# On-chip ordering in a graph network: block one-hots stored column by column, base slots brought into the rank matmul as two extra rows

## The chip, the cores and the metric

The kernel runs on one core of one Trainium2 chip. The metric is the device time of one execution in microseconds (us), as the median of several runs. The engines are named as in the profile: PE is TensorE's matmul, PEld its weight load, DVE VectorE, ACT ScalarE, POOL GpSimd, SP SyncE, which here issues DMAs alone.

## What is computed

Two graph layers on 12,500 nodes of 256 features and 200,000 edges, each followed by a residual and a layer norm: an attention layer with two heads and a two-step mean-aggregation layer. The reference, cut to its frame:

```python
edge_index = jnp.stack([src, dst])
x = _layernorm(x + _L0_gnn_ref(x, edge_index, ...), axis=-1)   # softmax over the edges of each src
x = _layernorm(x + _L1_gnn_ref(x, edge_index, ...), axis=-1)   # mean over the edges of each dst, twice
```

The edges come sorted by dst but not by src, and the attention layer sums over src. So the kernel orders the edges by the block of 128 nodes that src lies in, before it does anything else.

## The kernel before

The program is a row of blocks that run one after another: constants, `sort_edges` with `window_sort` inside, `project`, the gather pass of the attention layer, its end, and two gather passes of the second layer. The change lies in `window_sort` (L555 to L924) alone.

The 200,000 edges lie as 125 partitions (EP) of 1600 columns. `window_sort` takes them in 32 windows (NW) of 50 columns (WCOLS). For each window it finds for every edge a slot in an order by block (98 blocks, NB), moves the edges to these slots with a matmul, and scatters them to a list in DRAM in quads of four entries, at an address for each quad. Per window w:

- `hot_rows` (DVE, L794): `hot_block`, f16, is 1 where the edge's block is b. It is laid out block by block, [125, 98, 50], so the 98 values of one column lie 50 elements apart. Two windows are held.
- `count` (PE, L719): 50 matmuls with 98 columns each count the blocks in each of the 50 columns. ACT copies them (L685). `total` (PE, L729) sums them.
- `find_state` (DVE, L802 to L822): from the totals the first quad of each block, `first_quad` (L814), which ACT copies as row 64 under the counts (`copy_firsts`, L689), and what the addresses need. `find_address` (L827 to L834): the addresses of the quads.
- `ranks` (PE, L741, L745): five groups (SUBS) of ten columns, each group in two PSUM banks of five columns. One bank is a matmul of `rank_of` with 490 values of `hot_block`, which gives each edge its rank among the edges of its column and block plus a mark of 16384 at its own block, and on top five matmuls of 98 columns that add where the block's edges of this column begin (counts of earlier columns, four times the first quad).
- `slots_of` (DVE, L841): for each group a maximum over the 98 blocks, which picks the marked value. Two PSUM buffers alternate, so a group's matmuls wait for the reduction of two groups before.
- `decode` (DVE, L848 to L856) splits the slot; `place_hots` (L860, L865, L869) builds one-hots of row and column and multiplies in the payload; `place` (PE, L755), 50 matmuls, moves the edges; ACT (`high`, L695) and DVE (`move_out`, L878) turn the result into `moved`; POOL (L653) scatters it with 13 indirect DMAs a window, each window's after the landing of the last one's.

Each engine has its own order written out (`step`), and semaphores tie them. In the step of window w, DVE runs slots_of(w), decode(w), find_state(w+1), place_hots(w), find_address(w+1), move_out(w-1), hot_rows(w+2). PE runs ranks(w+1) groups 0 and 1, place(w), count(w+2), total(w+2), ranks(w+1) groups 2 to 4. SP does nothing in this block.

## Time and profile before

| | us |
|---|---|
| median of 3 runs (lowest, highest) | 8931.54 (8928.81, 8933.06) |
| profiled execution | 8932.06 |
| its span in the trace | 8930.2 |
| PE busy | 6299.0 (71%) |
| DVE busy | 5631.7 (63%) |
| POOL busy | 5513.5 (62%) |
| ACT busy | 2369.5 (27%) |

The span runs from the first to the last instruction of the profiled execution; the time around it is 1.9 us. Busy shares are averages over blocks that have nothing to do with each other. For a change in one block its own stretch has to be read.

### The profile page before, as it was taken

The numbers are of one execution on the slowest core, as the hardware profiler recorded it, in microseconds if no ns is written. First come the engines' busy times: TensorE is split into PE (matmuls) and PEld (weight loads), VectorE is DVE, ScalarE is ACT, GpSimd is POOL, SyncE is SP. The second block draws the span as 40 slices with busy tenths as digits, with TensorE's granted clock in tenths as the row PEclk, the third lists the DMA queues.
The fourth block names the chain that finished last, engine by engine and source line by source line (L and its number), as shares of the span: only waits on it lengthen the run. The fifth ranks groups of instructions, "written<-read, shape, count | busy, mean of one in ns | idle before, by whom it ended". The sixth has DMA issues, their size and how long they took to land. (4 is left out here: it accounts for less than half of the span.)

```text
span 8930.2 us, 130915 instructions
## 1 busy us (share of the span) xinstructions
PE 6299.0 (71%) x27737; PEld 4635.7 (52%) x27737; DVE 5631.7 (63%) x19046; ACT 2369.5 (27%) x8392; POOL 5513.5 (62%) x5670
## 2 busy tenths in 40 slices
PE   4588888678888888888656666666666666666664
PEld 3355555557777777777544444444444444444443
DVE  3655555468888888888855555555555555555556
ACT  0000000168888888888400000000011000000002
POOL 1033333467777777777157777777755777777775
PEclk9999999988888888888878777878788888888887
DMA  0000000333333333333644444444445344333434
GB/s 20 7 1 1 1 1 1 101 97 98 96 96 96 96 96 96 97 96 96 200 131 118 118 119 117 118 117 118 118 153 163 118 118 119 118 118 117 118 118 135
DMA packets 442839, 862.26 MB, mean 97 GB/s; under 512 B 107145, under 2 KB 275506, under 8 KB 442501
## 3 DMA queue, kind: packets, MB, share of 16 engines
q0 software_dynamic: 263072, 684.51, 27.0%
q1 hardware_dynamic: 139726, 136.13, 4.9%
q10 hardware_dynamic: 39703, 38.59, 1.3%
q14 instruction: 306, 2.51, 0.1%
q8 instruction: 32, 0.52, 0.0%
HBM read 765.43 MB, written 93.39 MB: 96 GB/s over the span
## 5 line engine op out<-in xcount | busy, mean ns | idle before, releaser
L1336 POOL DMA_INDIRECT rows_s<-through,wanted_s x3328 | 3150.9, 947 | 1052.2 <-issue 1012.0
L1801 PE MATMUL part_s<-rows_s,onehot_s 128*128 128x257 f32 (+1 forms) x6656 | 2261.2, 498 | 1624.3 <-DMA rows_s<-through,wanted_s 1622.8
L1801 PEld LDWEIGHTS part_s<-rows_s,onehot_s 128*128 128x128 f32 x6656 | 1558.6, 245 | 2247.0 <-issue 1508.6
L1336 POOL DMA_INDIRECT rows<-table,wanted x1760 | 1767.8, 1004 | 666.9 <-issue 503.8
L1831 DVE SCALAR_TENSOR_TENSOR acc<-part_s,share,acc 128x256 f32 x1664 | 805.5, 484 | 855.4 <-PE part_s L1801 825.4
L1834 DVE TENSOR_TENSOR acc<-acc,part_s 128x257 f32 x1664 | 704.7, 423 | 961.3 <-PE part_s L1801 935.6
L1770 ACT ACTIVATE own_T_s<-side_T_s 128x256 f32<-128x256 f32 x196 | 75.3, 384 | 3930.3 <-PE side_T_s L1782 3485.6
L1471 ACT ACTIVATE weighted<-rows,weighted 128x128 f32<-128x128 f32 x3520 | 1076.3, 389 | 14.2
L1818 DVE TENSOR_SCALAR onehot_s<-ramp,spot 128x128 f32<-128x128 f32 x3328 | 1028.3, 309 | 0.0
L1519 PE MATMUL part<-weighted,onehot_g 128*128 128x258 f32 x3520 | 1025.9, 434 | 0.2 <-ACT weighted L1471 0.2
L653 POOL DMA_INDIRECT list<-moved_w,address_w x416 | 454.9, 1093 | 911.1 <-DVE moved_w L878 774.5
L1519 PEld LDWEIGHTS part<-weighted,onehot_g 128*128 128x128 f32 x3520 | 637.5, 207 | 208.9 <-ACT weighted L1471 81.4
L1619 DVE SCALAR_TENSOR_TENSOR acc<-acc,factor,part 128x129 f32 x1760 | 600.9, 344 | 101.2 <-PE part L1519 100.6
L1579 DVE TENSOR_REDUCE top<-scores_t 128x4 f32<-128x1024 f32 x440 | 537.7, 1222 | 165.4 <-issue 116.3
L1459 ACT ACTIVATE scores<-onehot_g,t_edge 128x128 f32<-128x128 f32 x1760 | 558.7, 390 | 263.0 <-DVE onehot_g L1564 262.1
L1509 PE MATMUL scores_t<-ident,scores 128*128 128x128 f32 x3520 | 565.7, 296 | 4.1
L841 DVE TENSOR_REDUCE slot_w<-rank_w 125x10 f32<-125x980 f32 x160 | 185.5, 1175 | 560.6 <-PE rank_w L745 560.6
L1501 PE MATMUL hot_t<-ident,onehot_g 128*128 128x128 f32 x1760 | 311.0, 305 | 292.3 <-DVE onehot_g L1564 251.9
L1536 PEld LDWEIGHTS q_edge<-node,hot_node 128*128 128x128 f32 x3520 | 473.7, 209 | 14.0 <-issue 14.0
L1509 PEld LDWEIGHTS scores_t<-ident,scores 128*128 128x128 f32 x3520 | 437.5, 152 | 72.6 <-ACT scores L1459 68.4
L1536 PE MATMUL q_edge<-node,hot_node 128*128 128x4 f32 x3520 | 464.8, 255 | 1.2 <-DVE power L1637 1.2
L1501 PEld LDWEIGHTS hot_t<-ident,onehot_g 128*128 128x128 f32 x1760 | 224.3, 158 | 439.9 <-issue 403.3
(280 smaller groups left out, 7471.5 us busy)
## 6 DMA issues: line engine op xcount, KB each, us to landing
rows_s<-through,wanted_s POOLq DMA_INDIRECT x3328
rows<-table,wanted POOLq DMA_INDIRECT x1760
own<-table SPq DMA_DIRECT2D x14, 896.0 KB, 9.2
x<-total ACTq DMA_DIRECT2D x14, 896.0 KB, 8.4
through<-through_e ACTq DMA_DIRECT2D x14, 896.0 KB, 4.1
own_in_s<-x SPq DMA_DIRECT2D x98, 128.0 KB
rest<-own_r_s ACTq DMA_DIRECT2D x98, 128.0 KB
rest_m<-rest SPq DMA_DIRECT2D x14, 896.0 KB, 6.9
```

The costliest lines, as they stand in the source:

```text
L1336: pool.indirect_dma_start(out=k.rows[:, at, 0:width], out_offset=None, in_=table[:, :], in_offset=bass.IndirectOffsetOnAxis(ap=k.wanted[:, ...
L1459: last = act.activation(scores[:, 1, c, :], onehot[:, j % 4, c, :], ACT.Copy, scale=t_edge[:, j % 4, c, 1:2])
L1471: last = act.activation(weighted[:, j % 2, c, o:o + HD], k.rows[:, r * GROUP + c, h * HD:(h + 1) * HD], ACT.Copy, scale=weighted[:, j % 2, ...
L1509: last = pe.transpose(scores_t[:, h * GROUP + c, :], scores[:, h, c, :], k.ident[:, :])
L1519: mm = pe.matmul(part[:, (j % 2) * PAIRS + pair, 0:ACC], onehot[:, j % 4, c, :], weighted[:, j % 2, c, :], start=(of_pair == 0), stop=(of_ ...
L1536: mm = pe.matmul(q_edge[:, j % 2, c, :], hot_node[:, j % 2, c, :], node[:, j % 2, c // PAIR, :], start=True, stop=True)
L1579: dve.tensor_reduce(top[:, s, :, 1:PAIRS + 1], scores_t[:, :, :].rearrange("p (h c u) e -> p h c (u e)", h=HEADS, u=PAIR), X, ALU.max)
L1619: dve.scalar_tensor_tensor(mine, mine, factor[:, j % 4, h, c:c + 1], part[:, (j % 2) * PAIRS + c, h * (HD + 1):(h + 1) * (HD + 1)], ALU.mu ...
L1801: pe.matmul(part[:, c, 0:WIDE], onehot[:, j % 4, c, :], k.rows[:, r * GROUP + c, 0:WIDE], start=True, stop=True).then_inc(summed, 1)
L1818: ins = dve.tensor_scalar(onehot[:, j % 4, c, :], k.ramp[:, :], k.spot[:, ds(g * GROUP + c, 1)], None, ALU.is_equal)
L1831: dve.scalar_tensor_tensor(mine, part[:, c, 0:WIDE], k.share[:, ds(blocks[c], 1)], mine, ALU.mult, ALU.add).then_inc(added, 1)
L1834: dve.tensor_tensor(mine, mine, part[:, c, 0:WIDE], ALU.add).then_inc(added, 1)
```

## The change

`hot_block` is stored column by column, [128, 2, 50, 98]: the 98 values of a column are neighbours. `hot_rows` therefore compares one row of numbers, repeated 50 times, with keys of which each is held for 98 elements. The start of each block in each column (the base slot) is no longer added by five small matmuls a bank. One matmul for the whole window (`add_bases`) gives all 50 x 98 bases; ACT and DVE store them as a high part in f16 and the rest (`base_high`, `base_low`); SP writes them to DRAM and reads them back as rows 125 and 126 of `hot_block` (`keep`, `bring`), where `rank_of` has ones for them. A bank of ranks is then one matmul over 490 neighbouring values with 127 rows. The orders change too: PE runs add_bases(w+1), place(w), ranks(w+1) whole, count(w+2), total(w+2). DVE has move_out(w-1) directly after decode, place_hots before find_state, and base_low after find_address. `place` has one PSUM buffer in place of two.

```diff
--- before.py
+++ after.py
-        rank_of = tmp("rank_of", [EP, EP], F16)
+        number_row = tmp("number_row", [EP, NB], F16)
+        later = tmp("later", [P, EP])
+        is_base = tmp("is_base", [P, 1])
+        rank_of = tmp("rank_of", [P, EP], F16)
...
-        hot_block = tmp("hot_block", [EP, 2, NB, WCOLS], F16)
+        hot_block = tmp("hot_block", [P, 2, WCOLS, NB], F16)
+        base_row = tmp("base_row", [WCOLS, 2, 2, NB], F16)
...
-        place_p = c.enter_context(nc.psum_tensor("place_w", [P, 2, 512], F32))
+        base_p = c.enter_context(nc.psum_tensor("base_w", [P, 512], F32))[:, 0:NB]
+        place_p = c.enter_context(nc.psum_tensor("place_w", [P, 512], F32))
...
+            def keep(h):
+                sp.dma_start(k.bases[h].rearrange("a j b -> j a b"), base_row[:, h, :, :]).then_inc(bases_kept, 16)
+
+            def bring(h):
+                sp.dma_start(hot_block[BASE:BASE + BASES, h, :, :], k.bases[h]).then_inc(bases_in, 16)
+
+            for w in range(2):
+                sp.wait_ge(bases_out, w + 1)
+                if w:
+                    sp.wait_ge(bases_in, w * 16)
+                keep(w)
+                sp.wait_ge(bases_kept, w * 16 + 16)
+                bring(w)
...
+                    sp.wait_ge(bases_out, known)
+                    sp.wait_ge(bases_in, kept_before)
+                    keep(h)
+                    sp.wait_ge(bases_kept, kept_now)
+                    sp.wait_ge(ranked, ranks_before)
+                    bring(h)
...
-                    act.wait_ge(ranked, (w - 1) * SUBS)
+                    act.wait_ge(bases, w - 1)
...
+            def base_high(w, h):
+                act.wait_ge(bases, w + 1)
+                if not (isinstance(w, int) and w < 2):
+                    act.wait_ge(bases_kept, (w - 1) * 16)
+                act.activation(base_row[:, h, 0, :], base_p[0:WCOLS, :], ACT.Copy).then_inc(bases_high, 1)
...
                     copy_firsts(w + 1, 1 - h)
+                    base_high(w + 1, 1 - h)
...
-                                     hot_block[:, h, :, j], start=(j == 0), stop=(j == WCOLS - 1))
+                                     hot_block[0:EP, h, j, :], start=(j == 0), stop=(j == WCOLS - 1))
...
-            def ranks(w, h, subs):
-                if subs[0] == 0:
-                    pe.wait_ge(firsts_out, w + 1)
-                for n in subs:
+            def add_bases(w, h):
+                pe.wait_ge(firsts_out, w + 1)
+                if not (isinstance(w, int) and w == 0):
+                    pe.wait_ge(bases_out, w)
+                pe.matmul(base_p[0:WCOLS, :], earlier[0:65, :], counts[0:65, h, :], start=True,
+                          stop=True).then_inc(bases, 1)
+
+            def ranks(w, h):
+                pe.wait_ge(bases_in, w * 16 + 16)
+                for n in range(SUBS):
                     buf = (h * SUBS + n) % 2
                     if not (isinstance(w, int) and w == 0 and n < 2):
                         pe.wait_ge(slots_out, w * SUBS + n - 1)
                     for a in range(SUB // BANK):
                         at = n * SUB + a * BANK
-                        pe.matmul(rank[0:EP, buf, a, 0:BANK * NB].rearrange("p (c b) -> p c b", c=BANK), rank_of[:, :],
-                                  hot_block[:, h, :, at:at + BANK].rearrange("p b c -> p c b"), start=True, stop=False,
-                                  skip_group_check=True)
-                        for c in range(BANK):
-                            last = pe.matmul(rank[0:EP, buf, a, c * NB:(c + 1) * NB],
-                                             earlier[0:65, at + c:at + c + 1].to_broadcast([65, EP]),
-                                             counts[0:65, h, :], start=False, stop=True, skip_group_check=True)
+                        last = pe.matmul(rank[0:EP, buf, a, 0:BANK * NB], rank_of[0:BASE + BASES, :],
+                                         hot_block[0:BASE + BASES, h, at:at + BANK, :].rearrange("p c b -> p (c b)"),
+                                         start=True, stop=True)
                     last.then_inc(ranked, 1)
...
             def place(w, h):
                 pe.wait_ge(hots, w + 1)
-                if not (isinstance(w, int) and w < 2):
-                    pe.wait_ge(moved_out, w - 1)
+                if not (isinstance(w, int) and w == 0):
+                    pe.wait_ge(moved_out, w)
                 for j in range(WCOLS):
-                    last = pe.matmul(place_p[:, h, 0:2 * WC].rearrange("p (a c) -> p a c", a=2), hot_part[:, h, :, j],
+                    last = pe.matmul(place_p[:, 0:2 * WC].rearrange("p (a c) -> p a c", a=2), hot_part[:, h, :, j],
                                      valued[:, h, :, :, j], start=(j == 0), stop=(j == WCOLS - 1))
...
             def step(w, j, i):
                 h = j % 2
                 if more(w, 1):
-                    ranks(w + 1, 1 - h, range(0, 2))
+                    add_bases(w + 1, 1 - h)
                 place(w, h)
+                if more(w, 1):
+                    ranks(w + 1, 1 - h)
                 if more(w, 2):
                     count(w + 2, h)
                     total(w + 2, h)
-                if more(w, 1):
-                    ranks(w + 1, 1 - h, range(2, SUBS))
 
             pe.wait_ge(set_up, 1)
             pe.matmul(total_p[:, 0:NB], s.base[:, 0, :], k.ident[0:NB, 0:NB], start=True, stop=True).then_inc(based, 1)
             count(0, 0)
...
-                dve.tensor_tensor(hot_block[:, h, :, :], numbers[:, 0:NB, :],
-                                  key[:, ds(w * WCOLS, WCOLS)].unsqueeze(1).to_broadcast([EP, NB, WCOLS]),
+                dve.tensor_tensor(hot_block[0:EP, h, :, :], number_row[:, :].unsqueeze(1).to_broadcast([EP, WCOLS, NB]),
+                                  key[:, ds(w * WCOLS, WCOLS)].unsqueeze(2).to_broadcast([EP, WCOLS, NB]),
                                   ALU.is_equal).then_inc(hot, 1)
...
+            def base_low(w, h):
+                dve.wait_ge(bases_high, w + 1)
+                dve.tensor_tensor(base_row[:, h, 1, :], base_p[0:WCOLS, :], base_row[:, h, 0, :],
+                                  ALU.subtract).then_inc(bases_out, 1)
...
             def step(w, j, i):
                 h = j % 2
                 slots_of(w, h)
                 decode(w)
+                if not (isinstance(w, int) and w == 0):
+                    move_out(w - 1, 1 - h)
+                place_hots(w, h)
                 if more(w, 1):
                     find_state(w + 1, j + 1)
-                place_hots(w, h)
                 if more(w, 1):
                     find_address(w + 1, j + 1)
-                if not (isinstance(w, int) and w == 0):
-                    move_out(w - 1, 1 - h)
+                    base_low(w + 1, 1 - h)
                 if more(w, 2):
                     hot_rows(w + 2, h)
...
-            dve.scalar_tensor_tensor(rank_of[:, :], k.ident[0:EP, 0:EP], MARK, s.before[:, :], ALU.mult, ALU.add)
+            dve.tensor_copy(number_row[:, :], k.ramp[0:EP, 0:NB])
+            dve.tensor_scalar(is_base[:, :], k.place[:, 0:1], float(BASE), None, ALU.is_ge)
+            after_all(dve.tensor_scalar(later[:, :], k.ramp[:, 0:EP], k.place[:, 0:1], None, ALU.is_gt))
+            after_all(dve.tensor_scalar(later[:, :], later[:, :], is_base[:, 0:1], None, ALU.add))
+            dve.scalar_tensor_tensor(rank_of[:, :], k.ident[:, 0:EP], MARK, later[:, :], ALU.mult, ALU.add)
...
+        k.bases = [dram(f"bases{h}", (2, WCOLS, NB), F16) for h in range(2)]
...
```

## Rows read from the trace of the kernel before

**Rows 1.** Windows: us; PE, PEld, DVE, ACT, POOL busy; PEclk; DMA share; GB/s.

```profile
300.00:1640.00 1340.00, 1076.71 (x5154) 691.87 (x5154) 738.40 (x946) 27.90 (x97) 439.72 (x401) 1.00 0.01 1
```

**Rows 2.** Waits of the stretch 300 to 1660 us: total, times, longest.

```profile
DVE slot_w L841 <- PE rank_w L745: 560.6, 97, 14.8
```

**Rows 3.** Timeline, 950 to 1010 us: start, us, engine, line, op, tiles, idle before.

```profile
958.91 1.09 PE L741 MATMUL rank_w<-hot_block_w,rank_of_w 125*125 125x490 f16 x1
...
960.30 1.08 PE L741 MATMUL rank_w<-hot_block_w,rank_of_w 125*125 125x490 f16 x1
...
960.54 1.18 DVE L841 TENSOR_REDUCE slot_w<-rank_w 125x10 f32<-125x980 f32 x1 [14.66 <-PE rank_w L745]
...
966.09 1.18 DVE L841 TENSOR_REDUCE slot_w<-rank_w 125x10 f32<-125x980 f32 x1 [1.59 <-PE rank_w L745]
...
968.37 0.26 DVE L802 TENSOR_SCALAR total_i_w<-total_w 128x98 int32<-128x98 f32 x1
...
969.85 0.28 ACT L689 ACTIVATE counts_w<-first_quad_w 1x98 f16<-1x98 f16 x1 [12.61 <-DVE first_quad_w L814]
...
970.26 1.11 PE L741 MATMUL rank_w<-hot_block_w,rank_of_w 125*125 125x490 f16 x1 [4.21 <-ACT counts_w L689]
...
971.22 1.51 DVE L860 TENSOR_TENSOR hot_col_w<-numbers_w,at_col_w 125x2600 f16<-125x2600 f16 x1
...
978.90 1.48 DVE L827 TENSOR_TENSOR jumps_w<-reached_w,jump_w 128x1274 f32<-128x1274 f16 x1
...
979.04 9.99 PE L755 MATMUL place_w<-valued_w,hot_part_w 125*128 125x104 f16 x50 [2.99 <-DVE valued_w L869]
...
982.28 2.71 DVE L794 TENSOR_TENSOR hot_block_w<-numbers_w,key_w 125x4900 f16<-125x4900 f16 x1
...
983.11 2.72 POOL L653 DMA_INDIRECT list<-moved_w,address_w  x1 [23.30 <-DVE moved_w L878]
...
988.96 9.17 PE L719 MATMUL count_w<-hot_block_w,one_column_w 125*50 125x98 f16 x50
...
1001.77 1.18 DVE L841 TENSOR_REDUCE slot_w<-rank_w 125x10 f32<-125x980 f32 x1 [14.60 <-PE rank_w L745]
```

**Rows 4.** Timeline of the last window and the end of the sort.

```profile
1617.26 0.19 DVE L848 CAST slot_i_w<-slot_w 125x50 int32<-125x50 f32 x1
...
1618.27 1.51 DVE L860 TENSOR_TENSOR hot_col_w<-numbers_w,at_col_w 125x2600 f16<-125x2600 f16 x1
...
1626.09 9.99 PE L755 MATMUL place_w<-valued_w,hot_part_w 125*128 125x104 f16 x50 [10.08 <-DVE valued_w L869]
...
1645.86 0.97 POOL L653 DMA_INDIRECT list<-moved_w,address_w  x1 [2.69 <-DMA list<-moved_w,address_w]
...
1661.14 0.97 POOL L653 DMA_INDIRECT list<-moved_w,address_w  x1 [0.30 <-issue]
```

**Rows 5.** Timeline at 176 us: matmuls over neighbouring bf16 columns.

```profile
176.29 1.57 PE L281 MATMUL block_sum<-begun,ones_b 98*128 98x416 bf16 x4 [2.14 <-DVEq L394]
```

**Rows 6.** Instructions grouped by line and shape, DVE: count, busy us, mean ns.

```profile
L827 DVE TENSOR_TENSOR jumps_w<-reached_w,jump_w 128x1274 f32<-128x1274 f16 x32 | 47.4, 1480 | 0.0
...
L818 DVE TENSOR_TENSOR reached_w<-quad_no_w,first_quad_w 128x1274 f16<-128x1274 f16 x32 | 26.1, 817 | 0.0
```

**Rows 7.** Views of one tile: landing of SP's 128 KB own_in_s reads, and of the scatters.

```profile
DMA to landing us min/median/max: 2.0/2.1/4.0
...
DMA to landing us min/median/max: 2.1/3.7/7.9
```

**Rows 8.** Timeline of the gather pass at 3001 us.

```profile
3000.91 0.69 DVE L1570 TENSOR_TENSOR scores<-onehot_g,t_edge 128x512 f32<-128x512 f32 x1
...
3001.04 1.37 POOL L1336 DMA_INDIRECT rows<-table,wanted  x1 [0.30 <-issue]
```

**Rows 9.** Timeline of the first window.

```profile
321.90 0.26 DVE L802 TENSOR_SCALAR total_i_w<-total_w 128x98 int32<-128x98 f32 x1 [8.47 <-PE total_w L729]
...
348.92 0.19 DVE L848 CAST slot_i_w<-slot_w 125x50 int32<-125x50 f32 x1
```

More of the change, by code:

```diff
@@ L615, in window_sort @@
         firsts_out = sem("firsts_out")
+        bases = sem("bases")
+        bases_high = sem("bases_high")
+        bases_out = sem("bases_out")
+        bases_kept = sem("bases_kept")
+        bases_in = sem("bases_in")
         ranked = sem("ranked")
@@ L644, in more, with _ @@
             return not isinstance(w, int) or w + by < NW
+        BASE = EP
+        BASES = 2
+        @block.sync
+        def _(sp):
+            known = sp.alloc_register("window_known")
+            kept_before = sp.alloc_register("window_kept_before")
+            kept_now = sp.alloc_register("window_kept_now")
+            ranks_before = sp.alloc_register("window_ranks_before")
+            def keep(h):
[9 more added lines that the diff above has]
+                bring(w)
+            sp.reg_mov(known, 2)
+            sp.reg_mov(kept_before, 16)
+            sp.reg_mov(kept_now, 32)
+            sp.reg_mov(ranks_before, 0)
+            with sp.Fori(1, NW // 2):
+                for h in range(2):
+                    sp.reg_add(known, known, 1)
+                    sp.reg_add(kept_before, kept_before, 16)
+                    sp.reg_add(kept_now, kept_now, 16)
+                    sp.reg_add(ranks_before, ranks_before, SUBS)
+                    sp.wait_ge(bases_out, known)
[4 more added lines that the diff above has]
+                    bring(h)
         @block.gpsimd
@@ L694, in high @@
                     act.wait_ge(moved_out, w - 1)
-                act.activation(high_part[:, h, :], place_p[:, h, 0:WC], ACT.Identity, bias=pad_bias[:, 0:1],
+                act.activation(high_part[:, h, :], place_p[:, 0:WC], ACT.Identity, bias=pad_bias[:, 0:1],
                                scale=-float(PIECE)).then_inc(high_out, 1)
@@ L708, in _ @@
             copy_firsts(0, 0)
+            base_high(0, 0)
             copy_counts(1, 1)
@@ L773, in _ @@
             total(0, 0)
-            ranks(0, 0, range(0, 2))
+            add_bases(0, 0)
             count(1, 1)
             total(1, 1)
-            ranks(0, 0, range(2, SUBS))
+            ranks(0, 0)
             all_windows(pe, step)
@@ L877, in move_out @@
                     dve.wait_ge(scattered, (w - 1) * (16 * WQUADS))
-                dve.tensor_tensor(moved[:, h, :], high_part[:, h, :], place_p[:, h, WC:2 * WC],
+                dve.tensor_tensor(moved[:, h, :], high_part[:, h, :], place_p[:, WC:2 * WC],
                                   ALU.subtract).then_inc(moved_out, 1)
@@ L922, in _ @@
             find_address(0, 0)
+            base_low(0, 0)
             all_windows(dve, step)
```

## The prediction

> **What bounds the kernel now.** The blocks of this kernel run one after another, so what one of them gives up leaves the total. I first looked at which stretch the change touches. It is the windowed sort, about 308 to 1662 us. The table of windows shows it at a granted clock of 1.00, so TensorE is at its upper level (2.4 GHz), with PE busy 1077 of 1340 us and DVE 738 [rows 1]. Then the waits of that stretch: DVE's slot reductions wait 561 us for the rank matmuls [rows 2]. Then the timeline of one window. The first slot reduction comes at 960.54 and again at 1001.77, so a window takes 41.23 us, and each time DVE has been idle 14.6 us [rows 3].
>
> The loop, with T for the start of decode: DVE decodes, finds the next window's state (first op to ACT's copy 968.37 to 969.85, to PE's start 970.26) and builds the one-hots. Then PE runs place, 979.04 to 988.96 (9.92 us), count, 50 matmuls in 9.17 us, and the last three of the five rank groups, and DVE reduces the last one [rows 3]. Some 28 us of the loop are PE's. Two things in it stand out. A bank of ranks, 490 columns read with a step of 50 elements plus five small matmuls, repeats every 1.39 us (958.91 to 960.30) [rows 3]. And 98 columns of count, also with that step, take 0.183 us, 1.87 ns a column, whereas four 416-column matmuls over neighbouring elements end within 1.57 us, below 0.95 ns a column with the drain [rows 5]. The strided reading costs; how much of it is what rival C doubts.
>
> **The new order, part by part.** PE's order becomes add_bases(w+1), place(w), ranks(w+1), count(w+2), total(w+2). DVE's becomes slots, decode, move_out(w-1), place_hots, find_state, find_address, base_low, hot_rows. I follow one window from T.
>
> (1) Decode to the first one-hot op is 1.01 us, and place_hots to place's start 7.82 us, both from the last window, where no find_state lies between [rows 4]. move_out ahead of it adds about 0.15, my share for one short op of the 3.38 that find_address and move_out take together (978.90 to 982.28) [rows 3]. place_hots ends near T+8.9.
>
> (2) find_state now stands behind place_hots, and PE has add_bases ahead of place. So a new wait arises: place(w) is queued behind a matmul that needs ACT's copy of the next window's first quads. Its price is 1.48 to the copy and 0.41 to PE [rows 3], and 0.2 for the matmul itself. Place starts at T+10.95, where it started at T+11.8 before (979.04, T = 966.09 + 1.18). The reordering alone gains only 0.8 us.
>
> (3) Place is untouched, 9.92 us [rows 3], and ends at T+20.86.
>
> (4) Count's 9.17 us and total leave the loop, since ranks(w+1) now come ahead of them. They have to be done by find_state at T'+8.9 (T' is the next T). Count starts when the ranks end, about T'-1.2, and even at today's 9.17 us it and total end near T'+8.6. It is covered, by little if it gets no faster and by 4 us if its matmuls cost what five small ones do (0.1 each, from the bank's 0.49 below). If this cover fails, the loop pays the excess.
>
> (5) The ranks are ten matmuls of 490 neighbouring columns in place of ten strided ones and fifty small ones. Upper bound for one: the five 98-column matmuls of a bank, 490 columns too, with five weight loads. They take 0.69 with drain, and leave 0.90 of the 1.39 to the strided one, so 0.49 [rows 3]. Lower bound: half of the 416-column pace, 0.2. A group of two is then 0.6 to 1.2 with 0.2 of drain. I take 0.8, nearer to the small matmuls' row than to none. Behind it DVE's five reductions set the pace: 1.18 each, two ready ones overlap a little, and the next group's matmuls run under one of them. I take 5.6 for five. T' = T + 20.86 + 0.8 + 5.6, a window of **27.3 us**, where it was 41.23.
>
> (6) The bases go through DRAM. find_state takes 2.85 (968.37 to 971.22) and find_address 3.23 (the 3.38 without move_out) [rows 3], base_low 0.25 like other small ops on PSUM: it ends at T+15.2. SP then issues two transfers in a row, one that writes 100 pieces of 196 B and one that reads two rows of 9.8 KB, the second only when the first has landed. No row shows such small ones. Nearest are SP's 128 KB reads, 2.0 us least, 2.1 median, 4.0 most from issue to landing. The far end is the scatter's own small pieces, 3.7 median and 7.9 most [rows 7]. A transfer shorter than 2.0 can't be excluded, but gains nothing here. I take 2.2 each and 0.3 for the waits, 4.7, because both come from SP's queue while the DMA engines are nearly idle (share 0.01) [rows 1]. The bases land at T+19.9, and ranks can't start before T+20.86 anyway. **Cover 1.0 us**. The end of 2 x 3.7 + 0.3 gives T+22.9 and sticks out by 2.0. Behind this wait stand ranks, count and total on PE, and DVE's reductions.
>
> (7) hot_rows compares a row of numbers with one key held for 98 elements. Two bounds: 2.71 as now [rows 3], or one element a cycle. The multiply of 1274 mixed-type elements takes 1480 ns, the 16-bit one 817 [rows 6]; the difference of 663 ns over 1274 elements makes 2.55 more for 4900, so 5.3. Below nothing is excluded, as it does the same elements. I take 5.3: it runs T+15.2 to T+20.5, and the first reduction comes at T+21.7, so it costs nothing in the loop, with 1.2 us of cover. The Trainium skill (VectorE: DVE Perf Modes, "What auto-detection actually checks") says that two 16-bit elements a cycle need a step of plus or minus one in every tensor; by it the key's step of zero gives the slow value. With 2.71 the sum would be 2.6 us less, at the start only.
>
> (8) POOL. Its first scatter of a window starts while hot_block is being built, in all windows but the last two, and takes 2.72 [rows 3] where others take 0.97 [rows 4]. It ends 0.84 after DVE's op (982.28 + 2.71, 983.11 + 2.72) [rows 3]. The gather at 3001.04 ends 0.81 after an f32 op of 0.69 in the same way [rows 8]. So POOL is held by DVE ops with two inputs in SBUF. move_out now comes before place_hots: the first scatter is ready at T+2.1 but ends at T+9.7. With twelve more at 1.27 (1645.86 to 1661.14), holds behind jumps and hot_rows (some 5) and 2.7 for landing [rows 4], it is ready for the next at about T+33, T'+5.7, and is held by the next place_hots to T'+8.9 anyway. Slack 3 us. The Trainium skill (Advanced Engine Details and Errata, "Mode Summary") says that GpSimd and the two-port modes of VectorE block each other. The rows show the same for ops with two inputs. Were POOL not held at all, the last scatters would end some 7 us earlier, and the sum be 8492.
>
> **The sum**, against the profiled execution (8932.06 us, span 8930.2; the median of the runs is 8931.54, 0.5 less).
> Start: today find_state of window 0 begins at 321.9 and its T is 348.9 [rows 9]. Ahead of find_state come some small setup ops (+0.8, at 0.2 each), a longer hot_rows (+2.6) and a shorter count (9.17 to 5, -4.2): 321.1. Then find_state, find_address and base_low 6.3, the bases' way 4.7 (count(1) runs under both), 0.8 and 5.6: T = 338.5, so -10.4.
> 31 windows: today 348.9 to 1617.3 is 1268.3 [rows 4, 9]; then 31 x 27.3 = 846.3, so -422.
> End: today the last scatter ends 44.9 after the last T [rows 4]. New: 9.7 + 12 x 1.27 + 2.7, then 12 x 1.27 + 1.0, is 43.8, so -1.1.
> Together -433.5: 8932.1 - 433.5 = **8499 us**. The stages behind are untouched.
>
> **Rivals.** A, the bases come late: at 3.7 us a transfer the window is 29.3, +62 and +3 at the start, 8564. For it: two landings in series, with scatters in flight. Against: the idle engines. B, POOL becomes the bound: 18.9 of its own (13 scatters, landing) plus every DVE op that can hold it makes over 30 if they don't coincide with its waiting. Window 30.1, +87, 8586. Against: the hold by place_hots falls on its wait. C, it doesn't do what it says: the rank matmul's 0.90 is not due to the step. Then a group takes 1.8, PE sets the pace, the window is 20.86 + 9.0 + 0.2 + 1.2 = 31.3, +128, 8627. Against: rows 5. D, slower: the round trip of the bases through DRAM decides. The window grows with it one for one from 5.7 us on, and all is given back when the two transfers take 20 us (window 41.6). At 12 each it is 45.9, about 9095. For it: only far larger or crowded transfers; against: 7.9 us was the longest scatter.
>
> **How the numbers follow.** Forecast (window 26.9 to 27.9) 0.58, A 0.20, B 0.10, C 0.07, D 0.02, and 0.03 for less than 8480 (a rank group of 0.5 and a free POOL). The range runs from 8480 to 8590, leaving out C, D and the outer part of the rest. About 0.2% is what a measurement of this kernel can tell from no change. Faster 0.97, within it 0.01, slower 0.02.
>
> **What would show it.** The distance between first reductions should be 27.3. DVE waits about 1.2 us before each, on the ranks and not the bases' landing (A shows PE waiting for hot_block's DMA). The ranks' 490 columns take under 0.5 each (C: 0.9). hot_block takes 5.3. Place starts 0.2 behind add_bases. POOL's first scatter of a window is some 7 us long and ends 0.8 after place_hots. If POOL has no idle time left, B holds. I am wrong at once if PE's second half, count and total, ends later than find_state begins.

## The result

| | before | after |
|---|---|---|
| median (lowest, highest), us | 8931.12 (8928.81, 8933.06), 4 runs | 8465.4 (8459.35, 8470.24), 4 runs |
| ratio, 95% interval | | 0.9478 [0.9462, 0.9495] |
| profiled execution's span, us | 8930.2 | 8463.2 |
| PE, DVE, POOL busy, us | 6299.0, 5631.7, 5513.5 | 5938.2, 5712.4, 5743.5 |

5.2% faster, 467.0 us in the spans. I had forecast 8499 and a range from 8480 to 8590; the time lies 15 us below it. The span splits like this (before, after, difference), with T the start of decode and "gather" POOL's gathers of the attention layer:

| stretch | before | after | difference |
|---|---|---|---|
| start to T of the first window | 348.92 | 337.28 | -11.6 (forecast -10.4) |
| its 31 windows | 1268.3 | 892.6 | -375.7 (forecast -422) |
| last T to the last scatter's end | 44.9 | 40.4 | -4.4 (forecast -1.1) |
| from there to the first gather | 179.6 | 181.1 | +1.5 |
| first gather to last gather | 2423.1 | 2353.9 | **-69.2 (forecast 0)** |
| the rest | 4665.4 | 4657.9 | -7.5 (forecast 0) |

So the sort gave 42 us less than forecast, and a stage in which no line was changed gave 69 more. The last row took 4661 to 4667 us in the four programs whose gather pass is the long one and 4655 to 4667 in the other eleven; the cause of its 7.5 is not shown.

**The sort.** Windows of the profile over the sort after, in the columns of [rows 1], and what was waited for in it:

```profile
300.00:1260.00 960.00, 614.20 (x3586) 400.08 (x3586) 830.25 (x982) 35.78 (x129) 625.12 (x408) 0.57 0.02 2
```

```profile
DVE slot_w L906 <- PE rank_w L805: 86.6, 32, 7.8
PE rank_w L805 <- DMA hot_block_w<-bases: 27.4, 19, 5.0
```

DVE's 560.6 us of waiting for the ranks [rows 2] are 86.6. The granted clock, 1.00 before, is 0.57: TensorE is mostly at its lower level (1.2 GHz). One undisturbed window, against [rows 3]:

```profile
976.12 0.19 DVE L913 CAST slot_i_w<-slot_w 125x50 int32<-125x50 f32 x1
...
979.76 3.31 POOL L703 DMA_INDIRECT list<-moved_w,address_w  x1 [3.81 <-DMA list<-moved_w,address_w]
...
986.98 0.28 PE L794 MATMUL base_w<-counts_w,earlier_w 65*50 65x98 f16 x1 [8.02 <-ACT counts_w L739]
987.20 10.04 PE L815 MATMUL place_w<-valued_w,hot_part_w 125*128 125x104 f16 x50
...
991.31 5.24 DVE L854 TENSOR_TENSOR hot_block_w<-number_row_w,key_w 125x4900 f16<-125x4900 f16 x1
991.41 0.29 SPq L667 DMA_DIRECT2D bases<-base_row_w  x1
991.92 5.48 POOL L703 DMA_INDIRECT list<-moved_w,address_w  x1 [0.30 <-issue]
993.91 0.22 SPq L670 DMA_DIRECT2D hot_block_w<-bases  x1
997.06 1.81 PE L805 MATMUL rank_w<-hot_block_w,rank_of_w 127*125 127x490 f16 x4
...
998.09 5.87 DVE L906 TENSOR_REDUCE slot_w<-rank_w 125x10 f32<-125x980 f32 x5 [1.54 <-PE rank_w L805]
...
1004.00 0.19 DVE L913 CAST slot_i_w<-slot_w 125x50 int32<-125x50 f32 x1
```

T to place is 11.08 (forecast 10.95), place to the ranks 9.86 (9.92), from there to the first reduction 1.03 (0.8), five reductions with the step to decode 5.91 (5.6): 27.88. A window in which the bases are late:

```profile
464.24 10.04 PE L815 MATMUL place_w<-valued_w,hot_part_w 125*128 125x104 f16 x50
468.38 0.29 SPq L667 DMA_DIRECT2D bases<-base_row_w  x1
474.82 0.22 SPq L670 DMA_DIRECT2D hot_block_w<-bases  x1
479.30 1.89 PE L805 MATMUL rank_w<-hot_block_w,rank_of_w 127*125 127x490 f16 x4 [5.03 <-DMA hot_block_w<-bases]
```

Here the write took 6.4 us from its issue to that of the read, the read 4.5 to the ranks' start, and PE stood 5.0. From the first transfer's issue to the second's it took 1.4 to 6.4 us in the 32 windows, 3.8 on average, longest in the third to thirteenth. I had put 2.2 plus half of 0.3. The mean window is 28.79.

**The gather pass.** POOL's gathers, before and after (duration ns least, median, most; first and last start):

```profile
L1336 POOL DMA_INDIRECT rows<-table,wanted x1760: 940/946/1526, 1841.7 to 4264.8; - x196
```

```profile
L1407 POOL DMA_INDIRECT rows<-table,wanted x1760: 942/946/1435, 1451.4 to 3805.3; - x196
```

The waits of this stretch before show two of DVE for nothing that the profile knows ("issue"), 53 to 61 times with up to 3 us each. They are gone after:

```profile
DVE t_edge L1557 <- issue: 146.9, 61, 3.0
DVE top L1579 <- issue: 116.3, 53, 2.8
```

A loop turn of DVE's program holds eight groups and takes some 44 us; the pair comes once a turn. The timeline of before at one of them, and the windows around it:

```profile
2160.32 0.16 DVE L1667 COPY wanted<-row 128x4 int32 x1
2163.25 0.17 DVE L1557 TENSOR_TENSOR t_edge<-rows,t_low 128x8 f32<-128x8 f32 x1 [2.76 <-issue]
2165.52 1.23 DVE L1579 TENSOR_REDUCE top<-scores_t 128x4 f32<-128x1024 f32 x1 [2.10 <-issue]
```

```profile
2155.00:2160.00 5.00, 4.82 (x33) 3.65 (x32) 4.85 (x24) 4.93 (x19) 3.78 (x5) 1.00 0.35 99
2162.00:2167.00 5.00, 1.26 (x6) 0.59 (x4) 1.65 (x4) 1.27 (x6) 3.78 (x4) 0.85 0.40 107
2167.00:2172.00 5.00, 4.45 (x21) 4.46 (x22) 4.67 (x21) 3.92 (x14) 2.84 (x3) 0.50 0.29 83
```

DVE stands 4.9 us, PE runs dry, and then computes at the lower clock for 5 us and more. Over the whole pass the granted clock is 0.88 before and 1.00 after. What DVE waits for instead, after, is the landing of the gathers (before, then after):

```profile
DVE t_edge L1557 <- DMA rows<-table,wanted: 23.8, 14, 7.3
DVE t_edge L1628 <- DMA rows<-table,wanted: 373.4, 433, 7.3
```

The table of DMA queues names what moved: 306 packets of instructions on one queue before (268 of them between 1842 and 4260 us), 46 after:

```profile
q14 instruction: 306, 2.51, 0.1%
```

```profile
q14 instruction: 46, 0.38, 0.0%
```

**Theory F**: DVE's loop of 298 instructions has to be fetched anew in every turn, depending on where it lies in the instruction stream. The stands come before the loop's first operation (its second instruction) and before its second (its fourth), which would put a boundary of the fetched blocks just behind the loop's start. The change adds 15 instructions to DVE's program ahead of it (in the built programs the loop begins behind 1199 instructions before, 1214 after; what is loaded ahead of them isn't counted). The Trainium skill (Runtime: NRT & Kernel Launch, "Instruction fetch mechanics") states that code comes in blocks of 256 instructions, that two blocks are held, and that a taken branch to a block outside them makes the engine wait for a DMA. By it, 298 instructions that begin at the end of a block touch three blocks and cost a fetch each turn, and touch two if they begin with one. Its two stands a turn, of 2.76 and 2.10 us in the turn shown, and the packets of instructions agree. **Rival G**: a side effect of the sort that ran ahead (a colder TensorE, two more tensors in DRAM).

### The profile page after: what moved, and what is told of

The parts are those of the page before. It is cut to its first block and busy times, and to the rows that moved or that the text cites. A ratio compares the mean times of both kernels' runs of the same rounds, so it can differ in the third digit from the quotient of the medians.

```text
span 8463.2 us, 128148 instructions
## 1 busy us (share of the span) xinstructions
PE 5938.2 (70%) x26169; PEld 4124.4 (49%) x26169; DVE 5712.4 (67%) x19082; ACT 2421.3 (29%) x8424; POOL 5743.5 (68%) x5670
## 5 line engine op out<-in xcount | busy, mean ns | idle before, releaser
L1407 POOL DMA_INDIRECT rows<-table,wanted x1760 | 1819.4, 1034 | 546.3 <-issue 530.3
L703 POOL DMA_INDIRECT list<-moved_w,address_w x416 | 633.0, 1522 | 341.2 <-DVE moved_w L943 154.2
L1590 PEld LDWEIGHTS part<-weighted,onehot_g 128*128 128x128 f32 x3520 | 526.1, 188 | 350.2 <-ACT weighted L1542 182.1
L1580 PE MATMUL scores_t<-ident,scores 128*128 128x128 f32 x3520 | 547.9, 287 | 14.5
L1580 PEld LDWEIGHTS scores_t<-ident,scores 128*128 128x128 f32 x3520 | 371.1, 141 | 187.9 <-DVE scores L1641 113.9
L1607 PEld LDWEIGHTS q_edge<-node,hot_node 128*128 128x128 f32 x3520 | 427.2, 191 | 72.1 <-issue 72.1
L1572 PE MATMUL hot_t<-ident,onehot_g 128*128 128x128 f32 x1760 | 280.5, 282 | 92.0 <-DVE onehot_g L1635 69.7
L815 PE MATMUL place_w<-valued_w,hot_part_w 125*128 125x104 f16 x1600 | 320.5, 377 | 10.2 <-DVE valued_w L934 10.2
L1628 DVE TENSOR_TENSOR t_edge<-rows,t_low 128x8 f32<-128x8 f32 x440 | 73.7, 167 | 374.7 <-DMA rows<-table,wanted 374.4
```

The costliest lines, as they stand in the source:

```text
L703: pool.indirect_dma_start(out=flat, out_offset=bass.IndirectOffsetOnAxis(ap=address[:, j, q:q + 1], axis=0), in_=moved[:, j % 2, q * QUAD: ...
L1407: pool.indirect_dma_start(out=k.rows[:, at, 0:width], out_offset=None, in_=table[:, :], in_offset=bass.IndirectOffsetOnAxis(ap=k.wanted[:, ...
L1580: last = pe.transpose(scores_t[:, h * GROUP + c, :], scores[:, h, c, :], k.ident[:, :])
L1590: mm = pe.matmul(part[:, (j % 2) * PAIRS + pair, 0:ACC], onehot[:, j % 4, c, :], weighted[:, j % 2, c, :], start=(of_pair == 0), stop=(of_ ...
L1607: mm = pe.matmul(q_edge[:, j % 2, c, :], hot_node[:, j % 2, c, :], node[:, j % 2, c // PAIR, :], start=True, stop=True)
```

## The experiments

In each, the ratio is to the kernel before, run on the same chip.

**1. Three instructions more, kernel before.** At the end of window_sort's DVE program:

```diff
             move_out(NW - 1, (NW - 1) % 2)
+            for n in range(3):
+                dve.memset(key[:, n:n + 1], 0.0)
```

> The kernel before, with three one-element memsets added to VectorE's program at the end of the windowed sort (three instructions, 0.2 us in all, while VectorE waits for nothing that anyone needs). Theory F (instruction fetch): in the kernel before, VectorE stands 2.8 us before the first operation and 2.1 us before the third instruction of every turn of the attention layer's gather loop, because the loop's first two or three instructions lie at the end of one block of the instruction stream and the rest reaches two blocks further. Moved by three places the loop begins with a block: both stands vanish, first to last gather takes 2354 us instead of 2423, the instruction packets in that stretch fall from 268 to some 10, and the time is 8931.5 - 69 = 8862. Rival G (the pass got faster because the sort ahead of it left TensorE colder or DRAM laid out differently): three idle instructions change nothing, 8931.

8860.42 us (8859.26 to 8861.99), ratio 0.9923 [0.9906, 0.9939]. The gathers of this run:

```profile
L1338 POOL DMA_INDIRECT rows<-table,wanted x1760: 942/946/1428, 1842.0 to 4201.2; - x196
```

2359.2 us, and 46 packets of instructions; the granted clock of the pass is 0.99. F's time of 8862 holds to 2 us, its 2354 for the pass to 5. G is out, since the sort is untouched.

**2. One instruction more.** The same with `range(1)`.

> The same with one memset in place of three. Theory F: the block's edge lies between the loop's second and fourth instruction as now, and one place further the loop's first instruction or first two are still in the earlier block, so nothing changes: 8931, gather pass 2423, about 268 instruction packets. If the mere fact of an added instruction cured it, this would be 8862 as well. Rival G: 8931.

8928.66 (8924.83 to 8934.64), ratio 0.9999 [0.9989, 1.0008], 306 packets, pass 2423.7. It is the place, not the addition.

**3. 241 instructions more, changed kernel.** The same with `range(241)`.

> The changed kernel, with 241 one-element memsets added to VectorE's program behind its last move_out of the windowed sort, where it has some 16 us to spare under POOL's last scatters. The change itself added 15 instructions to VectorE's program ahead of the loop, and 15 + 241 = 256, which the Trainium skill (Runtime: NRT & Kernel Launch, Instruction fetch mechanics) gives as the size of a block of instructions. Theory F: the loop is back at the place in its block that it had before the change, the gather pass takes 2423 us again, and the time is 8465.4 + 69 = 8534, plus up to 3 if the memsets stick out. Rival G: the sort is that of the changed kernel, so the pass stays at 2354 and the time at 8465 to 8468.

8535.56 (8534.75 to 8547.10), ratio 0.9563 [0.9547, 0.9579].

```profile
L1409 POOL DMA_INDIRECT rows<-table,wanted x1760: 940/946/1522, 1446.8 to 3867.7; - x196
```

2420.9 us, 308 packets: the loss is back, with the new sort ahead of it. With 1 and 2 this shows the cause from both sides. The loop begins behind 1199, 1200 and 1455 instructions in the programs with stands, and behind 1202, 1203 (experiment 8), 1214 and 1226 (experiment 5) in those without. That fits a place that counts modulo 256; a divisor of 256 from 8 on would fit these seven too. How much of the 69 is DVE's standing and how much the lower clock behind it isn't separated: the two went together in every run.

**4. The layout alone**, with hot_rows written for it; small matmuls, orders and SP as before:

```diff
-        hot_block = tmp("hot_block", [EP, 2, NB, WCOLS], F16)
+        hot_block = tmp("hot_block", [EP, 2, WCOLS, NB], F16)
...
-                        pe.matmul(rank[0:EP, buf, a, 0:BANK * NB].rearrange("p (c b) -> p c b", c=BANK), rank_of[:, :],
-                                  hot_block[:, h, :, at:at + BANK].rearrange("p b c -> p c b"), start=True, stop=False,
+                        pe.matmul(rank[0:EP, buf, a, 0:BANK * NB], rank_of[:, :],
+                                  hot_block[:, h, at:at + BANK, :].rearrange("p c b -> p (c b)"), start=True, stop=False,
```

> The kernel before with hot_block stored column by column and nothing else: the small matmuls for the bases, both orders and SP as they were. If the step of 50 elements is what costs (my step 5), count falls from 9.17 us to about 3.7 and a bank from 1.39 to about 0.8, so a window loses 5.5 for count and 3 x 1.3 for the rank groups behind it: 41.2 - 9.5 = 31.7, the start loses about 9, and the time is 8931.5 - 295 - 9 = about 8627, if the gather pass stays at 2423 (VectorE's program grows by one instruction, as in the run before). Rival C (the step costs nothing): the window stays at 41.2 and the longer hot_rows shows only at the start, 8934.

8610.31 (8601.89 to 8612.54), ratio 0.9640 [0.9624, 0.9657]; first T 334.57, windows 31.10, pass 2422.3. Its timeline:

```profile
947.38 3.43 PE L720 MATMUL count_w<-hot_block_w,one_column_w 125*50 125x98 f16 x50
...
951.37 0.42 PE L742 MATMUL rank_w<-hot_block_w,rank_of_w 125*125 125x490 f16 x1
...
951.63 0.44 PE L746 MATMUL rank_w<-counts_w,earlier_w 65*125 65x98 f16 x5
...
951.91 0.39 PE L742 MATMUL rank_w<-hot_block_w,rank_of_w 125*125 125x490 f16 x1
```

The bank before, to compare, from which the prediction's 0.69 and 0.90 come:

```profile
958.91 1.09 PE L741 MATMUL rank_w<-hot_block_w,rank_of_w 125*125 125x490 f16 x1
959.82 0.69 PE L745 MATMUL rank_w<-counts_w,earlier_w 65*125 65x98 f16 x5
```

Count falls from 9.17 to 3.4 us, and a bank from 1.39 to 0.54 (951.37 to 951.91), at a granted clock of 1.00 as before (count's stretch is at 0.67). Rival C is refuted. The layout alone brings 321 of the 467 us, with the stands of the gather pass still there. The other 146 are those 69 and what the rest of the change gains on a window of 31.1.

**5. base_low ahead of find_address**, changed kernel:

```diff
                     find_state(w + 1, j + 1)
+                    base_low(w + 1, 1 - h)
                     find_address(w + 1, j + 1)
-                    base_low(w + 1, 1 - h)
```

> The changed kernel with base_low directly behind find_state, ahead of find_address, on VectorE. So the bases set out for DRAM 3.1 us earlier (988.3 instead of 991.4 in the window 976 to 1004) and are due some 4 us ahead of the end of place, and not 1. Theory A (in the windows of 28.5 to 33 us the ranks wait for the bases, my step 6): PE's 36 us of waits for hot_block's DMA vanish, all windows take the 27.8 of the undisturbed ones, 31 of them 862 instead of 892.6; with 3 us at the start the time is 8465 - 31 - 3 = 8431. Rival B (GpSimd's scatters set the pace of the slow windows): they stay, 892, and the time is 8462 to 8465.

8439.71 (8436.49 to 8453.71), ratio 0.9452 [0.9436, 0.9468]. First T 333.3, windows 27.5 to 28.1 with a mean of 27.85, and no wait for hot_block's DMA on PE, though the first transfer takes 1.4 to 5.4 us. The last T is at 1196.64, 33.2 earlier, as A has it; the whole gained 26, since this pass took 2360.8 and not 2353.9. Once more, beside experiment 10: 8451.72 (8442.04 to 8461.33), ratio 0.9448 [0.9432, 0.9464], windows 27.87 with first transfers of 4.1 us on average, where 3.6 were taken the first time.

> base_low ahead of find_address once more. The changed kernel itself came out at 8465 and, run again, at 8482, with windows of 28.79 and 29.19 us and the first transfer of the bases 3.7 and 4.2 us long on average. If these 17 us are the transfers' latency, this order, which has 4 us of cover, gives windows of 27.85 and 8440 again (within 4) whatever the transfers take this time. If something else differs from load to load, it is off by some 10 to 17 as well.

The windows held. The time is off by 12, but so is the kernel before on this chip (8943.32); the ratios agree.

**6. Keep issued twice** in series, changed kernel (the waits of SP and ACT count by 32):

```diff
                     keep(h)
+                    sp.wait_ge(bases_kept, kept_half)
+                    keep(h)
                     sp.wait_ge(bases_kept, kept_now)
```

> The changed kernel with the bases written to DRAM twice in a row, the second only when the first has landed: the price of lateness, rival D's slope. From the first transfer's issue to the second's it took 1.4 to 6.4 us in the changed kernel, 3.7 on average. If the window grows one for one once the bases are late, a further transfer of 3.7 less the 0.5 to 1 us of cover in the windows that have some gives 28.8 + 3.1 = 31.9, 31 x 3.1 = 96, 8561. If the trip is hidden after all, it stays at 8465.

8554.51 (8548.81 to 8566.48), ratio 0.9575 [0.9559, 0.9591], windows 31.41. PE waits for hot_block's DMA in all 31 windows:

```profile
PE rank_w L812 <- DMA hot_block_w<-bases: 107.7, 31, 8.6
```

Taken window by window, each of the late ones takes about 28.1 us and what the ranks stood behind the end of place, up to 8.6 us; a line through the 29 with over 0.3 of it has a slope of 1.00. So the window does grow one for one: rival D's slope is right, only the price is far from its breakeven.

**7. count and total ahead of the ranks again**, changed kernel:

```diff
                 place(w, h)
-                if more(w, 1):
-                    ranks(w + 1, 1 - h)
                 if more(w, 2):
                     count(w + 2, h)
                     total(w + 2, h)
+                if more(w, 1):
+                    ranks(w + 1, 1 - h)
```

> The changed kernel with count(w+2) and total(w+2) ahead of ranks(w+1) on TensorE again: the part of the new order that takes count off the loop (my step 4), undone. If my step is right, count's 3.4 to 4.3 and total's 0.6 stand between place and the ranks and the window grows by them less the lateness of the bases that they cover (1.0 a window on average): 28.8 + 4.4 - 1.0 = 32.2, 31 x 3.4 = 105, 8570. If something else than TensorE's chain set the window, it would stay below 8500.

8560.78 (8557.67 to 8566.90), ratio 0.9584 [0.9568, 0.9600], windows 31.75. Taking count off the loop is worth 95 us (105 expected); step 4 holds.

**8. Layout and orders without the trip through DRAM.** The kernel of experiment 4 with both new orders and four memsets behind the sort:

```diff
+                place(w, h)
                 if more(w, 1):
-                    ranks(w + 1, 1 - h, range(0, 2))
-                place(w, h)
+                    ranks(w + 1, 1 - h, range(0, SUBS))
                 if more(w, 2):
                     count(w + 2, h)
                     total(w + 2, h)
-                if more(w, 1):
-                    ranks(w + 1, 1 - h, range(2, SUBS))
```

> The kernel before with the new layout and both new orders, but with the five small matmuls a bank for the bases, and no trip through DRAM (and four memsets behind the sort, so that the gather loop lies well: pass 2354). Place then need not wait for find_state and starts near T+9.0, 2 us earlier than in the changed kernel, but a rank group takes 1.0 us at the upper clock and 1.9 at the lower one, where it takes 0.8. At the upper clock the five reductions still set the pace: 9.0 + 9.9 + 1.2 + 5.9 = 26.0, held to 26.5 to 27 by VectorE's own chain. At the lower one the ranks do: 9.0 + 9.9 + 5 x 1.9 + 1.2 = 29.6. I take 28: 335 + 31 x 28 = 1203 for the last T instead of 1230, time 8438 (8390 to 8490). If the trip through DRAM is worth its place in the change, this is slower than 8465; GpSimd with some 27 us a window of its own may set a floor of 27 to 28.

8497.79 (8493.20 to 8498.30), ratio 0.9514 [0.9498, 0.9529]. This is 60 us above the 8438 expected and outside its range: I had taken a window between those of the two clock levels, and it came out at 29.65, the value for the lower one (granted 0.56), where a rank group takes 1.9. So the two extra rows are worth 32 us as built (16 against experiment 9), and 58 in the order of experiment 5.

**9. The changed kernel again**: 8482.23 (8479.55 to 8489.86), ratio 0.9495 [0.9480, 0.9511].

> The changed kernel once more, beside the others. The gather pass took 2353.9 us in its profiled run and 2359 to 2361 in four other kernels whose loop lies well; if that is scatter between executions, it now takes 2354 to 2361, and the time is 8465 within 5.

The pass came as expected (2358.6, 5 above the first profile), the time didn't. Windows 29.19 with a first transfer of 4.2 us on average and the last T 13 us later. So the lateness of the bases differs between loads of the same program (whether with the load or with the chip isn't known), and the 8465 had the shorter transfers. The forecast's range would have been entered by 2 us here.

**10. Keeping TensorE busy.** Matmuls on constants into the free place buffer, ahead of add_bases: 48 of 128 columns in the changed kernel, then on the order of experiment 5 100 of them, then 34 of 512 columns.

```diff
+            def idle_work(w):
+                if not (isinstance(w, int) and w == 0):
+                    pe.wait_ge(moved_out, w)
+                for n in range(34):
+                    pe.matmul(place_p[:, 0:512], ones_h[0:EP, :],
+                              numbers[:, 0:128, :].rearrange("p a c -> p (a c)")[:, 0:512],
+                              start=True, stop=True)
...
+                idle_work(w)
                 if more(w, 1):
                     add_bases(w + 1, 1 - h)
                 place(w, h)
```

> The changed kernel with 48 matmuls of 128 columns on constants, into the free place buffer, ahead of add_bases, where TensorE stands idle for 8 us of each window. Theory: the rank matmuls run at the lower clock level (granted 0.55 to 0.61 in the sort), 0.41 to 0.45 us for 490 columns; kept busy, TensorE gets the upper one, and the two matmuls ahead of the first reduction take 0.4 us less a window, while the five reductions (5.9) and place (10.0, it took that at either level) stay: 31 x 0.4 = 12 us less, 8453. If the reductions were held by the ranks of the lower clock too, 5.9 falls to 5.6 and it is 8444. Rival: the clock doesn't rise, or rises and nothing waits for it, 8465.

> base_low ahead of find_address, as in the run that took all windows to 27.85, and 100 matmuls on constants ahead of add_bases, where 48 left a gap of 5.1 us after which TensorE was back at the lower clock. 100 of 59 ns last 5.9 us and leave 2 us. If the clock now stays at the upper level through place and ranks, the first reduction comes 0.4 to 0.5 us earlier and the windows take 27.4: 8439.7 - 31 x 0.45 = 8426. If GpSimd's 13 scatters and their landing set the 27.85 (its chain is nearly as long), the clock rises and the windows stay: 8440. If the filler runs at the lower clock it takes 10.7 us and delays add_bases by up to 3 us a window: 8530.

> base_low ahead of find_address, and 34 matmuls of 512 columns on constants ahead of add_bases. At the upper clock they take 34 x 0.213 = 7.2 us and leave under 1 us of the 8 that TensorE is idle, where 100 short ones left 2.6 to 2.9, after which place still ran at a granted clock of 0.50. If a gap of that length is what lets the clock fall, place and the ranks now run at 1.00 and the first reduction comes 0.4 us earlier: windows of 27.4, 8426. If GpSimd's chain sets the 27.85, the clock rises and the time stays at 8440. If the filler itself falls to the lower clock it takes 14.5 us, ends 6 to 7 us late, delays place and gives windows of 34: 8630.

48: 8486.67, ratio 0.9499 [0.9483, 0.9514], windows 29.15; against experiment 9's 8482 no gain. 100: 8469.20, above the 8426 and 8440 expected, ratio 0.9478 [0.9462, 0.9494]; most windows 27.8, but five of 33 to 36, in which the filler itself stood 29.1 us in ten waits for "issue" (82 packets on the other instruction queue against 28). 34 wide: 8446.07 (8438.83 to 8450.81), ratio 0.9445 [0.9429, 0.9461], windows 27.79; not told apart from experiment 5, and again not the 8426 of the upper clock. Windows of the last one's profile through one turn: filler, place in three pieces, ranks.

```profile
976.00:983.00 7.00, 6.92 (x33) 2.94 (x30) 6.90 (x7) 0.00 (x0) 5.76 (x4) 1.00 0.01 1
984.00:986.00 2.00, 2.00 (x11) 1.50 (x12) 1.97 (x5) 0.25 (x1) 1.43 (x2) 1.00 0.07 8
986.00:989.00 3.00, 3.00 (x17) 2.15 (x16) 2.93 (x4) 0.00 (x0) 2.39 (x3) 0.72 0.03 4
989.00:993.00 4.00, 4.00 (x23) 2.90 (x21) 4.00 (x1) 0.00 (x0) 4.00 (x1) 0.50 0.06 5
994.00:999.00 5.00, 4.36 (x10) 1.32 (x8) 4.13 (x4) 0.24 (x1) 3.78 (x5) 0.50 0.03 2
```

The filler is at the upper level, and the clock falls inside place, with PE at work without a gap there; between filler and place lie 0.84 us of idle and add_bases. In all three the ranks of the loop ran at 0.50. Their price can be read all the same from the ranks of the first window, ahead of the loop, which ran at 1.00 in the last kernel and at 0.50 in the changed one, both with no scatter in flight (the last kernel, then the changed one):

```profile
327.27 1.05 PE L813 MATMUL rank_w<-hot_block_w,rank_of_w 127*125 127x490 f16 x4 [0.17 <-DMA hot_block_w<-bases]
327.94 5.52 DVE L915 TENSOR_REDUCE slot_w<-rank_w 125x10 f32<-125x980 f32 x5 [1.19 <-PE rank_w L813]
```

```profile
330.26 1.89 PE L805 MATMUL rank_w<-hot_block_w,rank_of_w 127*125 127x490 f16 x4 [3.44 <-DMA hot_block_w<-bases]
331.37 5.87 DVE L906 TENSOR_REDUCE slot_w<-rank_w 125x10 f32<-125x980 f32 x5 [4.75 <-PE rank_w L805]
```

From the first matmul to the first reduction it took 0.67 us against 1.11, and from there to T (333.49, 337.28) 5.55 against 5.91. The lower clock costs 0.8 us here. Whether a window of the loop would gain as much, or GpSimd would set a floor of 27.8, stays open.

## Why the prediction was wrong

**The step that failed** is "The stages behind are untouched". No line of them was changed and no engine's work in them, but the place of their code in DVE's instruction stream was. It was worth 69 us, and experiments 1 to 3 show it. The waits of the kernel before held the clue: 263 us of DVE standing for "issue" in the gather pass, which I had not read because the stage was not the change's. Only 69 reached the end: without the stands DVE waits 373 us for the gathers to land, where it waited 24 before, so most of the standing lay where it would have waited anyway. Without this, the time would have been near 8535, as in experiment 3, inside the range and 36 above the forecast.

**Those 36** are 46 us of windows that were mis-sized, less 1 at the start, 3 at the end, and the 6 that the stages besides the pass came out shorter. The window: 27.3 forecast, 28.79 measured. Of the 1.5, 0.9 is step 6 (28.79 against the 27.85 of experiment 5, where the bases are never late): the transfer that writes the bases takes 3.8 us and not 2.2, as the scatter's landing (3.7 median) among my bounds would have said; I chose SP's large reads, the wrong neighbour. That was rival A, at 0.20, and experiments 5 and 6 confirm its mechanism; its price of 29.3 a window was nearer than mine. The other 0.6 is 0.1 for place's start, 0.2 for the first rank group, 0.3 for the reductions. Those last two are the clock: I had priced 0.8 and 5.6 from rows at the upper level and never asked which level the ranks would run at. At the upper one they take 0.67 and 5.55, at the lower one, where they ran, 1.0 to 1.1 and 5.9 (experiment 10). Why the clock fell is not shown; filling TensorE's idle time didn't bring it back for the ranks.

**What held.** The order of events in a window, 11.08 to place and 9.86 through it; the strided reading (C refuted by experiment 4); count off the loop (experiment 7); hot_rows at 5.24 for 5.3, hidden. The Trainium skill (VectorE: DVE Perf Modes, "What auto-detection actually checks"), as the prediction cites it, gives the slow value for a step of zero; the trace agrees, at 5.24. The first T came 1.2 us earlier than forecast.

**Step 8** was half right. POOL's first scatter was to stay held until T+9.7. It ends at T+6.95 in the window above (979.76 + 3.31 = 983.07), and the next one runs between place_hots' operations: POOL gets through where one DVE operation ends. A single long one does hold it, 5.48 us behind hot_rows' 5.24. The rule cited there from the Trainium skill (Advanced Engine Details and Errata, "Mode Summary") is for VectorE's two-port modes; the trace shows such a hold behind operations with two inputs in SBUF, for the length of one operation and not for a row of them. At the end, where two scatters were out by T+6.9 (1233.65 + 3.10 = 1236.75) and not one by T+9.7, it made the time 3.4 us shorter than forecast. Rival B did not decide: DVE and PE wait for no scatter in the loop. But POOL issued its scatters one behind the other and was idle only for their landing, 3.8 us in the window above, so there was little left.

## What to carry to other kernels

A change that adds or removes instructions on an engine moves the code of every later loop of that engine. Before calling later stages untouched, look at their waits for "issue" of some us that come once a turn and at the packets of the instruction queue; such a loop can be cured with idle instructions ahead of it, here 0.8% for three. Size a small transfer by the small ones in the trace, and put what feeds it as early as its inputs allow: moving one 0.25 us operation took the trip through DRAM off the path and gave the fastest kernels of this study. When a change takes work from TensorE (here from 80% busy in the sort to 64%), work out the matmul terms at both clock levels: the granted clock went from 1.00 to 0.57.

## What the runs showed that I had not expected

- DVE's place in the instruction stream: 4.9 us of standing in each turn of a loop of 298 instructions, gone when it is moved by 3 places, unchanged by 1, back after 241 more.
- TensorE's granted clock fell to 0.50 inside place while PE was busy all the time, after 7 us of filler at 1.00 and 0.84 us of idle. In the kernel before the same place ran at 1.00. The runs don't say why. Place takes 10.0 us at either level, so its 0.2 us for 104 strided columns does not follow the clock, while of neighbouring columns 512 take 0.22 us at the upper level (34 in 7.51 us in the last filler) and 490 take 0.41 or more at the lower one.
- The write of 19 KB in 196-byte pieces took 1.4 us in the first two windows, when no scatter was in flight, and once more in the twentieth. It took up to 6.4 in the others, and its mean differed by 0.4 us between two loads of one program.
